# Batch-norm statistics of a graph convolution: the mean from degrees and summed edge features, the squares split between TensorE and VectorE

## What was changed

The running sum of `v` is dropped. Its place is taken by sums that are made in other places: GpSimd adds the edge features of every batch (`e_acc`) and ScalarE's copy of the turned one-hot also gives its row sums (`accum_out`), that is, how often each node occurs in the batch; GpSimd stores these counts. `stage_gate_norm` turns the counts, orders them into degrees of nodes, weighs the rows of `h` with them, and multiplies the three sums with the weights. In `stage_conv_stats` TensorE now adds the squares of four of the seven tiles into the PSUM bank (one fp32 matmul per batch) and VectorE those of the other three. The copy of `place` goes from ScalarE to GpSimd, and `square` has four buffers in place of two.

```diff
 def stage_conv_spread(nc, m, src3, out_count, e_acc):
                 def tail(it, i, k):
...
+                    nc.gpsimd.tensor_tensor(e_acc[:], e_acc[:], rec[:, i, :, 0:EF], ALU.add).then_inc(folded, 1)
                     nc.gpsimd.tensor_copy(u[:, i, C * W:C * W + C], rec[:, i, :, EF + 1])
+                    pool.wait_ge(folded, it + 2)
...
                     nc.gpsimd.indirect_dma_start(rows_d, bass.IndirectOffsetOnAxis(index[:, i, :], 0),
                                                  u[:, i, :], None).then_inc(scattered[i], 16)
+                    pool.wait_ge(turned_s, it + 1)
+                    nc.gpsimd.tensor_copy(out_count[:, bass.ds(it, 1)], count_now[:, i:i + 1]).then_inc(counted, 1)
...
+                    if not isinstance(it, int) or it > 3:
+                        act.wait_ge(counted, it - 3)
                     act.sem_inc(gate, 1)
-                    nc.scalar.copy(turned[:, i, :, :], turn_ps[:], saturate=False)
+                    nc.scalar.activation(turned[:, i, :, :], turn_ps[:], ACT.Copy, accum_out=count_now[:, i:i + 1], saturate=False)
                     nc.scalar.copy(e_turned[:, i, :, :], e_ps[:]).then_inc(turned_s, 1)
...
 def stage_conv_stats(nc, m, dst3, in_count, square_tiles, square_acc):
-        square = sb("square", [P, 2, BATCH, W])
+        square = sb("square", [P, 4, BATCH, W])
...
+            @block.gpsimd
+            def _(pool):
+                def step(it, s, i, k, more, _):
+                    n = s * 4 + i
+                    pool.wait_ge(came[n % 6], (k * 2 + n // 6) * 16 + 16)
+                    pool.sem_inc(gate, 1)
+                    nc.gpsimd.tensor_copy(place[:, bass.ds(it, 1)], u[:, n % 6, C * W + C:UW]).then_inc(placed, 1)
+                    pool.wait_ge(turned_s, it + 1)
+                    nc.gpsimd.tensor_copy(in_count[:, bass.ds(it, 1)], count_now[:, i:i + 1]).then_inc(counted, 1)
+                each12(pool, step)
...
-                    nc.vector.tensor_tensor(square_acc[:], square_acc[:], square[:, j, :, :], ALU.add).then_inc(added, 1)
+                    nc.vector.tensor_tensor(square_acc[:], square_acc[:], square[:, j, 4:BATCH, :], ALU.add).then_inc(added, 1)
...
-                    dve.wait_ge(totaled, it + 1)
...
-                    nc.scalar.copy(turned[:, i, :, :], turn_ps[:], saturate=False).then_inc(turned_s, 1)
+                    nc.scalar.activation(turned[:, i, :, :], turn_ps[:], ACT.Copy, accum_out=count_now[:, i:i + 1],
+                                         saturate=False).then_inc(turned_s, 1)
...
                     act.wait_ge(valued, it + 3)
-                    act.wait_ge(added, it + 2)
+                    act.wait_ge(added, it + 1)
+                    act.wait_ge(totaled, it + 1)
+                    act.wait_ge(placed, it + 1)
                     act.sem_inc(gate, 1)
-                    nc.scalar.copy(place[:, bass.ds(it, 1)], u[:, (s * 4 + i) % 6, C * W + C:UW])
-                    nc.scalar.square(square[:, i % 2, :, :], v[:, i % 2, :, :]).then_inc(squared, 1)
+                    nc.scalar.square(square[:, i, :, :], v[:, i % 2, :, :]).then_inc(squared, 1)
...
-                    if not isinstance(it, int) or it > 0:
-                        add_up(it - 1, (i - 1) % 2)
+                    if not isinstance(it, int) or it > 1:
+                        add_up(it - 2, (i - 2) % 4)

                 def add_up(it, j):
-                    pe.wait_ge(valued, it + 3)
+                    pe.wait_ge(squared, it + 3)
                     pe.sem_inc(gate, 1)
-                    nc.tensor.matmul(total_ps.rearrange("p c w -> p (c w)"), m.ident[:], v[:, j, 0:4, :].rearrange("p c w -> p (c w)"),
-                                     start=False, stop=False)
-                    nc.tensor.matmul(total_ps[:, 0:BATCH - 4, :].rearrange("p c w -> p (c w)"), m.ident[:],
-                                     v[:, j, 4:BATCH, :].rearrange("p c w -> p (c w)"), start=False, stop=False).then_inc(totaled, 1)
+                    nc.tensor.matmul(total_ps.rearrange("p c w -> p (c w)"), m.ident[:], square[:, j, 0:4, :].rearrange("p c w -> p (c w)"),
+                                     start=False, stop=False).then_inc(totaled, 1)
```

More of the change, by code:

```diff
@@ L358, in stage_count @@
         over = sb("over", [P, 2, QR, NBK])
-        table, table_i = sb("table", [P, 2, QR]), sb("table_i", [P, 2, QR], i32)
+        table, table_i = m.table_f, sb("table_i", [P, 2, QR], i32)
         count_ps, before_ps, turn_ps, total_ps, start_ps = (ps(n) for n in ("count_ps", "before_ps", "turn_ps", "total_ps", "start_ps"))
@@ L975, in edge_weights @@
 def edge_weights(nc, m, o, parts):
+    o.then(nc.vector.tensor_copy(m.w_kept[:], m.w_edge[0:EF, 0:2 * F]))
     o.then(nc.vector.tensor_scalar(m.w_edge[:], m.w_edge[:], 2.0, None, ALU.mult))
@@ L1112, in split_row, with stage_gate_norm, sb, ps @@
         nc.gpsimd.tensor_tensor(row_part3[:, at, 2, :], row[:, at, :], row_part3[:, at, 1, :], ALU.subtract)
-def stage_gate_norm(nc, m, sum_acc, square_acc, scale, shift):
-    ctx, (order, summed, var_sem, std_sem) = stage(nc, ["gn_order", "gn_summed", "gn_var", "gn_std"])
-    with ctx:
-        ps = ctx.enter_context(nc.psum_tensor("gn_ps", [P, 2, 512], fp32))
-        mu = ctx.enter_context(nc.sbuf_tensor("gn_mu", [P, 2 * F], fp32))
-        var = ctx.enter_context(nc.sbuf_tensor("gn_var", [P, 2 * F], fp32))
-        with nc.Block() as block:
+def stage_gate_norm(nc, m, e_acc, out_count, in_count, square_tiles, square_acc, scale, shift):
+    ctx, (order, numbered, blocked, turned, kept, counted, degreed, weighed, spread, evened, laid, summed, var_sem, std_sem) = stage(nc, [
+        "gn_" + s for s in ("order", "numbered", "blocked", "turned", "kept", "counted", "degreed", "weighed", "spread", "evened",
+                            "laid", "summed", "var", "std")])
+    R = NBT // QR
+    with ctx:
+        def sb(n, s):
+            return ctx.enter_context(nc.sbuf_tensor(f"gn_{n}", s, fp32))
+        def ps(n, s):
+            return ctx.enter_context(nc.psum_tensor(f"gn_{n}", s, fp32))
+        turn_ps, degree_ps, node_ps, edge_ps, sum_ps = (ps("turn_ps", [P, 2, 4, P]), ps("degree_ps", [P, 2, 256]), ps("node_ps", [P, 512]),
+                                                        ps("edge_ps", [P, 512]), ps("ps", [P, 2, 512]))
+        mu, var = sb("mu", [P, 2 * F]), sb("var", [P, 2 * F])
+        number, block_hot = sb("number", [P, NB]), sb("block_hot", [P, 2 * QR, NB])
+        counts, degree = sb("counts", [P, 2, QR, P]), sb("degree", [P, NB, 2])
+        nodes, edges = sb("nodes", [F + 1, 2, P]), sb("edges", [EF, P])
+        with nc.Block() as block:
+            @block.gpsimd
+            def _(pool):
+                nc.gpsimd.iota(number[:], pattern=[[1, NB]], base=0, channel_multiplier=0,
+                               allow_small_or_imprecise_dtypes=True).then_inc(numbered, 1)
+                pool.wait_ge(numbered, 1)
+                nc.gpsimd.memset(nodes[F:F + 1, 1, :], float(E)).then_inc(laid, 1)
@@ L1123, in _ @@
             @block.tensor
             def _(pe):
[L1125 to L1129, removed]
+                for i, count in enumerate((out_count, in_count)):
[3 more added lines that the diff above has]
+                    last.then_inc(turned, 1)
@@ new lines, in _ @@
+                for c in range(BATCH):
+                    last = nc.tensor.matmul(edge_ps[0:EF, 0:P], e_acc[:, c, :], m.ones[:], start=c == 0, stop=c == BATCH - 1)
+                last.then_inc(spread, 1)
+                for c in range(4):
+                    nc.tensor.matmul(sum_ps[:, 1, 0:2 * F], m.ones[:], square_tiles[:, c, :], start=c == 0, stop=False)
+                for c in range(BATCH - 4):
+                    nc.tensor.matmul(sum_ps[:, 1, 0:2 * F], m.ones[:], square_acc[:, c, :], start=False, stop=c == BATCH - 5)
@@ new lines, in _ @@
+                pe.wait_ge(blocked, 1)
+                for i in range(2):
+                    pe.wait_ge(kept, i + 1)
+                    for q in range(QR):
+                        last = nc.tensor.matmul(degree_ps[:, i, 0:NB], counts[0:R, i, q, :], block_hot[0:R, i * QR + q, :],
+                                                start=q == 0, stop=q == QR - 1)
+                last.then_inc(counted, 1)
+                pe.wait_ge(degreed, 2)
+                for b in range(NB):
+                    last = nc.tensor.matmul(node_ps[0:F, 0:2], m.H[:, b, :], degree[:, b, :], start=b == 0, stop=b == NB - 1)
@@ L1133, in _ @@
                 o = Order(dve, order)
+                dve.wait_ge(numbered, 1)
+                nc.vector.tensor_tensor(block_hot[:], b2(number[:], 2 * QR), b3(m.table_f[:].rearrange("p i q -> p (i q)"), NB),
+                                        ALU.is_equal).then_inc(blocked, 1)
+                dve.wait_ge(counted, 1)
+                nc.vector.tensor_scalar(degree[:, :, 0], degree_ps[:, 0, 0:NB], 0.5, None, ALU.mult).then_inc(degreed, 1)
```

(75 more changed lines are left out.)

## What the kernel has to compute

```python
z = jnp.concatenate([node_feats[src], node_feats[dst], edge_feats], axis=1)     # 64 + 64 + 32
gate = jax.nn.sigmoid(_bn(z @ W_int + b_int, g_int, be_int))
upd = jax.nn.softplus(_bn(z @ W_upd + b_upd, g_upd, be_upd))
agg = jax.ops.segment_sum(gate * upd, dst, num_segments=N_NODES)

def _bn(x, gamma, beta):
    mu = jnp.mean(x, axis=0)
    var = jnp.mean(jnp.square(x - mu), axis=0)
    return gamma * (x - mu) * jax.lax.rsqrt(var + EPS) + beta
```

## Baseline

| | |
|---|---|
| time before, median of 3 | 12527.54 us (12514.3 to 12538.33) |
| profiled execution, its own time | 12513.76 us |
| its span | 12512.0 us |
| `stage_conv_spread`, from its first turned tile to its last | 2779.4 to 3751.6 us |
| `stage_conv_stats`, from its first `v` to its last sum | 3790.7 to 4689 us |
| `stage_gate_norm` | 4692.7 to about 4702 us |
| busy share of the span | PE 70%, PEld 59%, DVE 70%, ACT 50%, POOL 41% |
| mean granted TensorE clock | 0.926 |

### Profiler output for the unedited kernel

How to read it: one execution, slowest core, us unless ns; L and a number is a source line. 1 busy time by engine, 2 the same in 40 slices (tenths; PEclk the granted TensorE clock), 3 DMA queues, 4 the chain that set the end, 5 groups by cost and what they waited for, 6 DMA issues and landing times. The chain is left out here.

```text
span 12512.0 us, 449388 instructions
## 1 busy us (share of the span) xinstructions
PE 8792.8 (70%) x151630; PEld 7432.5 (59%) x151643; DVE 8702.1 (70%) x21889; ACT 6293.5 (50%) x14808; POOL 5092.0 (41%) x5203
## 2 busy tenths in 40 slices
PE   6333333348888997996776877677876788766877
PEld 6333333348886777886556656466674576754855
DVE  5566565658889999996666775756757657667356
ACT  0122121228886778996106337864368653577410
POOL 2666666644440001111650652624616426255056
PEclk9999999999999998998889889988889898898988
DMA  5444443228888987996868888858878588886987
GB/s 199 144 148 146 148 146 101 73 67 317 316 316 237 258 250 265 323 322 230 271 188 330 230 228 305 249 209 254 234 289 252 181 285 239 271 265 211 360 283 221
DMA packets 1297605, 2928.45 MB, mean 234 GB/s; under 512 B 381368, under 2 KB 925682, under 8 KB 1272400
## 3 DMA queue, kind: packets, MB, share of 16 engines
q1 hardware_dynamic: 956540, 1976.18, 45.9%
q0 software_dynamic: 296704, 823.09, 23.5%
q10 hardware_dynamic: 44116, 125.96, 3.5%
HBM read 1753.54 MB, written 1104.99 MB: 228 GB/s over the span
## 5 line engine op out<-in xcount | busy, mean ns | idle before, releaser
L563 POOL DMA_INDIRECT rows_s<-place_rec,place_index x1568 | 1518.8, 969 | 970.8 <-issue 540.8
L645 PE MATMUL place_slot_ps<-place_runs,place_oh_turned 50*128 50x100 f32 x3136 | 726.7, 423 | 1426.5 <-DVE place_runs L684 1179.1
L645 PEld LDWEIGHTS place_slot_ps<-place_runs,place_oh_turned 50*128 50x128 f32 x3136 | 683.4, 327 | 1465.2 <-issue 1464.9
L2865 POOL DMA_INDIRECT hop_x<-cols_all,hop_index x864 | 982.4, 1137 | 1341.1 <-ACT hop_index L2872 749.1
L2881 ACT ACTIVATE hop_parts<-hop_x,mask 128x64 f32<-128x64 f32 x5184 | 1285.2, 334 | 186.1 <-remote 78.9
L2928 PEld LDWEIGHTS hop_sums_ps<-hop_parts,hop_onehot 128*128 128x128 bf16 x18144 | 699.7, 102 | 802.3 <-issue 784.0
L2928 PE MATMUL hop_sums_ps<-hop_parts,hop_onehot 128*128 128x64 bf16 x18144 | 804.3, 201 | 500.6 <-issue 468.5
L1763 POOL DMA_DIRECT2D cm_onehot<-hot_d x288 | 152.1, 528 | 1775.8 <-POOLq L107 978.0
L2667 POOL DMA_INDIRECT mask_cols<-cols_all,mask_index x432 | 671.8, 1555 | 459.8 <-ACT mask_index L2694 364.5
L2904 DVE TENSOR_TENSOR hop_parts<-hop_parts 128x448 f32<-128x448 f32 x864 | 540.2, 625 | 351.0 <-issue 278.3
L2700 ACT ACTIVATE mask_cols<-mask_own_ps 128x448 f32<-128x448 f32 x432 | 234.3, 542 | 1076.1 <-PE mask_own_ps L2734 764.4
(11 more groups left out here) (477 smaller groups left out, 29761.7 us busy)
## 6 DMA issues: line engine op xcount, KB each, us to landing
cols_all<-att_in_rows SPq DMA_DIRECT2D x216, 896.0 KB
mask_onehot<-hot_s SPq DMA_DIRECT2D x108, 1792.0 KB
cols_all<-hop_in_rows SPq DMA_DIRECT2D x216, 896.0 KB
hop_onehot<-hot_s SPq DMA_DIRECT2D x864, 224.0 KB
rows_all<-blank SPq DMA_DIRECT2D x72, 1808.0 KB
ct_u<-rows_all SPq DMA_DIRECT2D x288, 452.0 KB
cm_v<-rows_all SPq DMA_DIRECT2D x288, 448.0 KB
cm_onehot<-hot_d POOLq DMA_DIRECT2D x288, 448.0 KB
```

Source lines behind the costliest of these rows:

```text
L563: nc.gpsimd.indirect_dma_start(m.rows_s.rearrange("p n w -> (p n) w"), bass.IndirectOffsetOnAxis(index[:, j, t:t + 1], 0), rec[:, j, t, :] ...
L645: last = nc.tensor.matmul(slot_ps[b][:, t, 0:2 * NBK], oh_turned[:, b, t, :], runs[:, b, t, :], start=True, stop=True)
L2865: nc.gpsimd.indirect_dma_start(x[:, n, :, :].rearrange("p c f -> p (c f)"), None, table, bass.IndirectOffsetOnAxis(index[:, n:n + 1], 0)). ...
```

## Timing with the edit

Change in run time: +0.86%.

The changed kernel takes 12628.35 us (median of 8 runs, 12612.09 to 12641.5); the kernel before, run beside it, takes 12518.75 us. The ratio is 1.0086, with a 95% interval from 1.0075 to 1.0097: slower by 0.9%, about 110 us. The profiled executions say the same: spans of 12621.9 and 12512.0 us.

The account below looks back on a forecast made before the run. The prediction took TensorE and VectorE together to bound the statistics stage, with a loop just behind, and ScalarE's copy to close the spread stage's loop. It summed 12528 - 35 + 35 + 22 = 12550 us, range 12490 to 12605.

Parts of the forecast that it names:

- one term that was set to nothing: Spread stage: GpSimd, busy 446 of 972 us, absorbs its edge sums; no time was added for them.
- The step that failed: Spread stage: GpSimd, busy 446 of 972 us, was said to absorb its edge sums, at no cost.
- ScalarE's row sums in the spread stage: Spread stage: the added 0.19 us accumulator read shows as 0.1 to 0.2 us per batch, +30 to +55, taken +35 us.
- a loop that was taken to be closed: Spread stage: TensorE's next turn waits for ScalarE's copy, 73.4 us of it; ScalarE is busy 863 of 972 us.
- The statistics stage: Statistics stage: from 3.12 to 3.0 us per batch, -35 us, as TensorE's and VectorE's gains do not arrive whole.
- the loop over ScalarE: Statistics stage: ScalarE, TensorE and VectorE hand-overs, 6.24 us for two batches, shortened only to about 6.0 us.
- The gate norm: Gate norm: over 100 more matmul passes, most small, and several hand-overs with nothing beside them, +22 us.

Follow-up runs that it names:

- the spread stage as it was: Changed kernel without the spread stage's edge sums, row sums and count copies (source counts constant, edge sum zero), against the kernel before: 12528.82 us, ratio 1.0000.

## Review

### Why the prediction was wrong

The forecast was 12550 us, with a range from 12490 to 12605 us; the kernel took 12628.35 us. Slower was the likeliest of the three outcomes by the forecast, but not by this much: one term that was set to nothing decided the result.

**The main cause.** GpSimd's addition of the edge features, one 128x224 fp32 instruction per batch in the spread stage, holds up VectorE. With it taken out, the changed kernel took 12528.91 us, the time of the kernel before (ratio 1.0000, 0.9991 to 1.0010), 99 us less than with it. With a memset that is no shorter in its place (845 against 785 ns), which reads no SBUF, it took 12550.03 us, and the two slowed VectorE instructions had their old durations: the index of the scatter, one element per partition, 156 ns, and the last split of the edge features 392 ns, against 597 and 784 ns in the changed kernel. Put alone into the kernel before, the addition cost 0.44% (0.29 to 0.60); the rest of the 0.86% came only together with the row sums and the copies of the counts. In 247 of 250 batches of the changed kernel the index starts inside the addition and ends about 0.02 us after it. So the main part of the loss, 68 of the 100 us that the addition takes in the spread stage, needs GpSimd's instruction to read SBUF, and what it slows in the changed kernel are VectorE instructions with two SBUF inputs. The Trainium skill's page "SBUF — State Buffer", section "Who interferes with whom", states such a conflict: a VectorE instruction with two SBUF inputs contends with a GpSimd instruction that reads SBUF, not with one that only writes, and whoever comes second waits for the whole of the other. By that rule the memset had to leave the index alone, and the trace agrees: 0.16 us inside it, 0.60 us beside the addition. The ports themselves are in no trace.

**The step that failed** is the one that said GpSimd would absorb its edge sums, at a cost of nothing, because it was busy only 446 of the 972 us of the spread stage. The idle time of an engine says whether its own stream can take more, and it could. It says nothing on what its instructions do to VectorE, which was busy 820 us of the same 972. TensorE's next turn of a one-hot needs VectorE's last split of the edge features: before, that split ended 2.4 us of the turn's wait, in the changed kernel 172.3 us. VectorE lost 0.39 us in the split and 0.44 us in the index per batch (784 - 392 and 597 - 159 ns), and the batch got 0.38 us longer (108.7 us over 287 batches). Part of the lost time went into the 0.34 us per batch for which VectorE had stood idle ahead of the index; of these 93.7 us in all, 2.0 us are left.

**ScalarE's row sums in the spread stage** were given +35 us, for a read of the accumulator of 0.19 us in a loop that was taken to be closed (TensorE's next turn waits for ScalarE's copy). With the addition taken out, row sums and count copies together lengthened the stage by 8.5 us; with the row sums alone taken out of the changed kernel the stage was 0.1 us shorter. The term was mis-sized twice. The read is 0.19 us long but begins before the copy has ended: from one copy's start to the next it is 0.90 us with it (3201.84 to 3202.74 in the run without the addition) and 0.80 us without (3201.56 to 3202.36 before), so 0.10 us a batch, 29 us over the stage. And the loop was not closed: between 2850 and 3700 us, ScalarE stands idle for 62 us ahead of its copy of TensorE's products with the spread stage as it was, and for 45 us with row sums but no addition, so some 17 us of the added time went into this idle time.

**The statistics stage** was given -35 us and gave -24 (895.5 to 871.5 us). The forecast took 0.64 us off TensorE and 0.5 us off VectorE per batch; their busy times fell by 0.50 and 0.52 us (899.0 to 753.9 us and 880.9 to 732.4 us over the stage). That this would arrive only in small part was right, and for the reason given: behind the two full engines lay the loop over ScalarE. The period came out at 3.04 us, forecast 3.0. In the changed kernel TensorE's turn waits 110.8 us for ScalarE's turned tile, with the accumulator read in it. The term is 11 us too large.

**The gate norm** was given +22 us and cost +13.7 (10.9 to 24.6 us from the last `v` to the mean). The estimate priced each of the small matmul passes at the 0.2 us of the 128x128 ones; the 98 passes with 64 weight columns and two moving columns took 8.65 us, 0.09 us each.

The terms apart from the failed one add up to +35 - 35 + 22 = +22 us by the forecast and 8.5 - 24.0 + 13.7 = -1.8 us by the runs, which fits the ratio of 1.0000 that the kernel without the addition shows. What stays open is which of GpSimd's instructions the split waited for. It starts before the shown end of GpSimd's indirect DMA and the shown start of its count copy, and the spans on GpSimd are rough. The DMA alone does not do it: in the kernel before the split starts 0.46 us after the one-hot's end and the DMA ends 0.91 us after it, much as in the changed kernel (0.46 and 0.90 us; all are medians), and the split takes 0.39 us. Only that its wait goes with an addition that reads SBUF is shown.

### What to carry to other kernels

An idle GpSimd is not free room beside a busy VectorE. Before moving elementwise work there, look for VectorE instructions with two SBUF inputs in the same loop, and count a wait of up to the GpSimd instruction's length at each that may meet it; where the loop runs through VectorE, part of that wait is lost time (here 0.83 us of longer instructions made 0.38 us of period, in part because VectorE had 0.34 us of idle time per batch to give). And when two engines are both full, look for the loop right behind them before booking a gain on either: here 0.5 us less on each was worth 0.08 us per batch.

### What the runs showed of the hardware

VectorE also holds up GpSimd's indirect DMA. In nearly every batch this instruction begins while VectorE makes a one-hot, which has two SBUF inputs (248 of 252 batches of the kernel before, 247 of 249 of the changed one; with the memset in 105 of 241 only). Then it ends 0.89 to 0.96 us after the one-hot does, whether it began 0.1 us, 0.2 us or 0.95 us ahead of the one-hot's end. In one batch of the changed kernel it begins at 3301.75 and the one-hot ends at 3302.39; the DMA's span ends at 3303.29. With the addition alone in the kernel before, the rows are

```profile
3201.21 1.07 DVE L1426 TENSOR_TENSOR cs_onehot<-iota_p,cs_rec 128x896 bf16<-128x896 f32 x1
...
3201.33 1.86 POOL L1407 DMA_INDIRECT rows_all<-cs_u,cs_index  x1 [0.58 <-issue]
```

one-hot to 3202.28, DMA to 3203.19. Read so, its span of 1.86 us is 0.95 us of waiting and 0.91 us of work, and a group's mean of GpSimd DMA time (1104 to 1522 ns in these kernels) tells of VectorE as much as of the DMA.

An instruction of VectorE with a single SBUF input can wait too: the shift of 128x224 uint32 words (0.28 us) had a mean of 1187 ns with the memset in the addition's place and 727 ns with the addition alone in the kernel before. The Trainium skill's page "SBUF — State Buffer", section "Who interferes with whom", says that `tensor_scalar` can enter a mode that uses both of VectorE's ports, its own and the one it shares with GpSimd, and then contends with GpSimd. Both traces agree with that: the slowed shifts end 0.13 to 0.14 us after the memset or the addition that they overlap (24 of 31 with the memset, 30 of 30 with the addition). The mode itself is not in them.
